# 256-column attention scores: two heads in one PSUM bank and one exponential

**Profiler page.** How to read it: one execution, slowest core, us unless ns; L and a number is a source line. 1 busy time by engine, 2 the same in 40 slices (tenths; PEclk the granted TensorE clock), 3 DMA queues, 4 the chain that set the end, 5 groups by cost and what they waited for, 6 DMA issues and landing times.

```text
span 756.2 us, 15447 instructions
## 1 busy us (share of the span) xinstructions
PE 727.9 (96%) x5290; PEld 512.6 (68%) x5290; DVE 683.6 (90%) x1989; ACT 507.7 (67%) x1022; POOL 261.1 (35%) x362
## 2 busy tenths in 40 slices
PE   6999999998999999999999999999999999999987
PEld 5787888787776555555555555555555687888876
DVE  5989999999699999999999999999984689989896
ACT  5544444414437999999999999999999734444441
POOL 2143435008742322323322223356245203443420
PEclk9999999999999999999999999999999999999999
DMA  9100000006963313433223433524322000000001
GB/s 322 59 1 0 1 1 1 1 2 208 280 212 75 74 21 74 97 82 78 48 45 78 90 81 102 125 52 89 85 68 53 13 5 0 1 29 1 29 1 55
DMA packets 28013, 49.87 MB, mean 66 GB/s; under 512 B 4896, under 2 KB 13248, under 8 KB 27424
## 3 DMA queue, kind: packets, MB, share of 16 engines
q1 hardware_dynamic: 27936, 48.90, 25.0%
HBM read 20.35 MB, written 14.88 MB: 47 GB/s over the span
## 4 chain that ended last, share of the span: by engine, by line
PE 60%; DVE 30%; ACT 3%; issue 3%; POOL 2%; DMA 1%; PEldq 0%; PEld 0%; DVEq 0%; POOLq 0%; ACTq 0%
PE att_o_ps L1612 14%; DVE att_scratch L1686 12%; PE att_s_ps L1596 11%; PE ffn_gate L218 8%; PE att_m_ps L1555 7%; PE ffn_up L218 7%; PE ffn_y_ps L364 6%; DVE ffn_hs L557 3%; DVE ffn_h L599 2%; PE out_y_ps L1276 2%; DVE ffn_xn L181 2%; DVE att_scratch L1683 1%; PE att_s_ps L1564 1%; DVE ffn_rank L543 1%; ACT q L1058 1%
## 5 line engine op out<-in xcount | busy, mean ns | idle before, releaser
L1739 ACT ACTIVATE att_probs<-att_s_ps 128x512 f32<-128x512 f32 x626 | 301.2, 576 | 13.5 <-PE att_s_ps L1596 9.4
L1686 DVE CUSTOM_DVE_ANT_0 att_scratch<-att_m_ps,att_causal 128x384 bf16<-128x384 f32 (+3 forms) x512 | 220.4, 486 | 9.3 <-PE att_m_ps L1555 7.9
L1555 PE MATMUL att_m_ps<-k,q 64*128 64x256 f32 (+3 forms) x768 | 204.8, 360 | 2.5 <-DVE att_maxima L1686 2.1
L1596 PE MATMUL att_s_ps<-q,k 64*128 64x512 f32 (+2 forms) x750 | 204.2, 381 | 0.1
L1596 PEld LDWEIGHTS att_s_ps<-q,k 64*128 64x128 f32 x750 | 117.8, 184 | 72.4 <-ACT att_probs L1739 52.4
L1612 PE MATMUL att_o_ps<-att_probs,att_vs 128*32 128x512 f32 (+3 forms) x1536 | 156.4, 496 | 0.1
L1791 POOL TENSOR_SCALAR_AFFINE_SELECT att_probs<-att_probs 128x512 f32<-128x512 f32 x128 | 80.2, 639 | 212.2 <-ACT att_probs L1739 212.2
L1555 PEld LDWEIGHTS att_m_ps<-k,q 64*128 64x128 f32 x768 | 120.2, 184 | 41.2 <-DVE att_maxima L1686 23.1
L664 POOL TENSOR_TENSOR ffn_hs_lo<-ffn_hs,ffn_hs_hi 128x512 fp32r<-128x512 f32 x48 | 76.6, 1620 | 107.0 <-ACT ffn_hs_hi L459 107.0
L488 ACT ACTIVATE ffn_a<-ffn_h 128x512 f32<-128x512 f32 x64 | 40.5, 632 | 103.2 <-DVE ffn_h L599 103.2
L1689 DVE TENSOR_REDUCE att_maxima<-att_m_ps 128x1 f32<-128x512 f32 x128 | 86.7, 687 | 2.5 <-PE att_m_ps L1555 0.6
(11 more groups left out here) (141 smaller groups left out, 1336.5 us busy)
## 6 DMA issues: line engine op xcount, KB each, us to landing
q_rows<-qkv_parts SPq DMA_DIRECT2D x16, 512.0 KB, 4.3
q<-q_rows SPq DMA_DIRECT2D x32, 256.0 KB, 4.5
q<-q SPq DMA_DIRECT2D x16, 512.0 KB, 4.6
k<-k_rows SPq DMA_DIRECT2D x16, 160.0 KB, 5.3
k_rows<-qkv_parts SPq DMA_DIRECT2D x8, 256.0 KB, 3.2
k<-k SPq DMA_DIRECT2D x16, 128.0 KB, 4.7
out_num<-att_sums SPq DMA_DIRECT2D x128, 16.0 KB
x<-in_x SPq DMA_DIRECT2D x1, 1536.0 KB, 11.4
```

What stands on the lines that cost most here:

```text
L1555: pe.matmul(m_ps[unit_bank(n)][:, COLUMNS[m]], q[g % 2][m_lane, t // TPC, h, t % TPC * P:(t % TPC + 1) * P], k[g % 2][m_lane, keys], start ...
L1596: last = pe.matmul(s_all[S_BANK["s", n]][:, at:at + w], k[g % 2][lane, kb * P:(kb + 1) * P], q[g % 2][lane, qc, h, q0:q0 + w], start=True, ...
L1686: dve.tensor_tensor_reduce(out=scratch[bank][:, at], in0=m_ps[bank][:, at], in1=causal[:, N - n:], scale=1.0, scalar=LOWEST, op0=ALU.add, ...
L1739: act.activation(probs[u % len(probs)][:, h, SPAN[u]], s_all[S_BANK["s", n]][:, SPAN[u]], ACT.Exp, scale=SCALE).then_inc(exp_done, 1)
```

**Timings so far.**

| | us |
|---|---|
| median of 3 runs | 757.62 |
| lowest, highest | 757.5, 759.47 |
| profiled execution, its own time | 758.07 |
| its span in the profile | 756.2 |
| TensorE busy, share of the span | 727.9, 96% |
| VectorE busy | 683.6, 90% |
| ScalarE busy | 507.7, 67% |
| GpSimd busy | 261.1, 35% |

**Task.**

```python
k_rep = jnp.repeat(k, KV_REPEAT, axis=1)
v_rep = jnp.repeat(v, KV_REPEAT, axis=1)
scores = jnp.einsum('bhqd,bhkd->bhqk', q, k_rep) / scale
scores = jnp.where((kpos > qpos)[None, None], -jnp.inf, scores)
attn = jax.nn.softmax(scores, axis=-1)
out = jnp.einsum('bhqk,bhkd->bhqd', attn, v_rep)
```

**Change tried.** In each chunk, the unit of 256 columns (`ends[2]`) is placed at column 0 and its scores are computed for two heads into one bank, columns 0 to 255 and 256 to 511; one exponential of 128x512 takes both. A group has 36 score steps in place of 40, and the counts that semaphores wait for follow. Value products, masks, maxima and the banks' number stay. The order strings lose four `s` per group.

```diff
-        S_UNITS += [(qc, [piece]) for piece in full + ends[:1]] + [(qc, [ends[2]]), (qc, [ends[1], joined])]
+        halved = (ends[2][0], ends[2][1], 2 * P, 0)
+        S_UNITS += [(qc, [piece]) for piece in full + ends[:1]] + [(qc, [halved]), (qc, [ends[1], joined])]
...
+    S_STEPS = [(u, heads) for u in range(SU)
+               for heads in (((0, 1), (2, 3)) if 2 * (SPAN[u].stop - SPAN[u].start) == N else ((0,), (1,), (2,), (3,)))]
+    SS = len(S_STEPS)
+    STEPS_TO = [sum(unit < u for unit, _ in S_STEPS) for u in range(SU + 1)]
...
     ORDER = ("sdsmsmvmssdsmmvdmsmssmvtsmdsmmssm"
-             "vsmmssmsvsmsmssmvsmsmsmsvsmsssmsm"
-             "smsvmssmssmvssmmsvtmsm")
+             "vsmmssmsvsmsmssmvsmsmsmsvmssmsmsm"
+             "svmssmssmvsmmsvtmm")
...
-    FIRST_HEADS = (AHEAD + LEAD_IN) * QPK
+    FIRST_HEADS = STEPS_TO[AHEAD + LEAD_IN]
...
     FIRST_ORDER = ("ssmdsmvmsssmmdsmvssmmsssmsmvtmsdm"
-                   "msdmsvmsmssmvsmsmsvmssmsmsvsssmms"
-                   "smsvtmsssmsmvsmssmvmsm")
+                   "msdmsvmsmssmvsmsmsvmssmsmvssmmssm"
+                   "svtmsssmsmvsmsmvmm")
     LAST_TWO = ("msdmsmsvsmssmvsdmstmssvsmsmmdssmv"
-                "mssmsmsvsmsdsmvsmssmsvsmssmmssssv"
-                "ssmsvssvtsssppsssssvsssssppssssvv"
-                "sssspppsssspvsssssvvsssssvvxvv")
+                "mssmsmsvsmsdsmvsmssmsvmsmmssssvss"
+                "msvssvtsppsssssvsssssppssssvvssss"
+                "pppsssspvssssvvssssvvxvv")
...
-            for kb, q0, w, at in pieces:
-                last = pe.matmul(s_all[S_BANK["s", n]][:, at:at + w], k[g % 2][lane, kb * P:(kb + 1) * P],
-                                 q[g % 2][lane, qc, h, q0:q0 + w], start=True, stop=True)
+            for i, h in enumerate(heads):
+                for kb, q0, w, at in pieces:
+                    last = pe.matmul(s_all[S_BANK["s", n]][:, i * width + at:i * width + at + w], k[g % 2][lane, kb * P:(kb + 1) * P],
+                                     q[g % 2][lane, qc, h, q0:q0 + w], start=True, stop=True)
...
-            act.activation(probs[u % len(probs)][:, h, SPAN[u]], s_all[S_BANK["s", n]][:, SPAN[u]], ACT.Exp,
-                           scale=SCALE).then_inc(exp_done, 1)
+            width = SPAN[u].stop - SPAN[u].start
+            scores = s_all[S_BANK["s", n]][:, SPAN[u].start:SPAN[u].start + len(heads) * width]
+            act.activation(probs[u % len(probs)][:, heads[0]:heads[-1] + 1, SPAN[u]],
+                           scores.rearrange("p (h q) -> p h q", h=len(heads)), ACT.Exp, scale=SCALE).then_inc(exp_done, 1)
```

More of the change, by code:

```diff
@@ L1317, in attention_programs @@
         joined = (ends[3][0], ends[3][1], P, 0)
-        S_UNITS += [(qc, [piece]) for piece in full + ends[:1]] + [(qc, [ends[2]]), (qc, [ends[1], joined])]
+        halved = (ends[2][0], ends[2][1], 2 * P, 0)
+        S_UNITS += [(qc, [piece]) for piece in full + ends[:1]] + [(qc, [halved]), (qc, [ends[1], joined])]
     SU = len(S_UNITS)
-    SPAN = [slice(min(at for *_, at in pieces), N) for _, pieces in S_UNITS]
+    SPAN = [slice(min(at for *_, at in pieces), max(w + at for _, _, w, at in pieces)) for _, pieces in S_UNITS]
     MASKS = [[at for kb, _, _, at in pieces if kb >= TPC * qc] for qc, pieces in S_UNITS]
     DIAGONAL = [u for u in range(SU) if MASKS[u]]
+    S_STEPS = [(u, heads) for u in range(SU)
+               for heads in (((0, 1), (2, 3)) if 2 * (SPAN[u].stop - SPAN[u].start) == N else ((0,), (1,), (2,), (3,)))]
+    SS = len(S_STEPS)
+    STEPS_TO = [sum(unit < u for unit, _ in S_STEPS) for u in range(SU + 1)]
     CHUNK_FIRST = [[q for q, _ in S_UNITS].index(qc) for qc in range(QC)]
@@ L1384, in attention_programs @@
     SPARES = (N, N, HALF)
-    FIRST_HEADS = (AHEAD + LEAD_IN) * QPK
-    assert [ORDER.count(kind) for kind in "smtvd"] == [SU * QPK, len(M_FILLS), QC, SU, PAIRS]
+    FIRST_HEADS = STEPS_TO[AHEAD + LEAD_IN]
+    assert [ORDER.count(kind) for kind in "smtvd"] == [SS, len(M_FILLS), QC, SU, PAIRS]
     assert FIRST_MAXIMA in FILL_FIRST
     FIRST_ORDER = ("ssmdsmvmsssmmdsmvssmmsssmsmvtmsdm"
-                   "msdmsvmsmssmvsmsmsvmssmsmsvsssmms"
-                   "smsvtmsssmsmvsmssmvmsm")
+                   "msdmsvmsmssmvsmsmsvmssmsmvssmmssm"
+                   "svtmsssmsmvsmsmvmm")
     LAST_TWO = ("msdmsmsvsmssmvsdmstmssvsmsmmdssmv"
-                "mssmsmsvsmsdsmvsmssmsvsmssmmssssv"
-                "ssmsvssvtsssppsssssvsssssppssssvv"
-                "sssspppsssspvsssssvvsssssvvxvv")
+                "mssmsmsvsmsdsmvsmssmsvmsmmssssvss"
+                "msvssvtsppsssssvsssssppssssvvssss"
+                "pppsssspvssssvvssssvvxvv")
     assert sorted(FIRST_ORDER) == sorted(ORDER) and LAST_TWO.count("p") == 2 * EARLY_PAIRS and LAST_TWO.count("x") == 1
@@ L1406, in steps @@
             if kind == "s":
-                n += (g * SU + AHEAD) * QPK
-                if FIRST_HEADS <= n < GROUPS * SU * QPK:
+                n += g * SS + STEPS_TO[AHEAD]
+                if FIRST_HEADS <= n < GROUPS * SS:
                     yield kind, n
@@ L1514, in attention_programs @@
     TRANSPOSED_AT = ALL_STEPS.index(("x", 0))
-    FIVE_FROM = max((LAST * SU + AHEAD) * QPK, next(n for kind, n in ALL_STEPS[RING_END:] if kind == "s"))
-    FIVE_HEADS = range(FIVE_FROM, next((n for kind, n in ALL_STEPS[TRANSPOSED_AT:] if kind == "s"), GROUPS * SU * QPK))
+    FIVE_FROM = max(LAST * SS + STEPS_TO[AHEAD], next(n for kind, n in ALL_STEPS[RING_END:] if kind == "s"))
+    FIVE_HEADS = range(FIVE_FROM, next((n for kind, n in ALL_STEPS[TRANSPOSED_AT:] if kind == "s"), GROUPS * SS))
     s_all = [*s_ps, *m_spare]
@@ L1584, in s_head @@
         def s_head(n):
-            g, u, h = n // (SU * QPK), n // QPK % SU, n % QPK
+            g, (u, heads) = n // SS, S_STEPS[n % SS]
             qc, pieces = S_UNITS[u]
-            if h == 0 and u == 0:
+            width = SPAN[u].stop - SPAN[u].start
+            if n % SS == 0:
                 pe.wait_ge(s_loaded[g % 2], 16 * 2 * (g // 2 + 1))
-            if h == 0 and u in CHUNK_FIRST:
+            if u in CHUNK_FIRST and n % SS == STEPS_TO[u]:
                 pe.wait_ge(shift_loaded[qc], 16 * SHIFT * (g + 1))
             wait_score_bank(pe, ("s", n))
-            lane = m_lane if g == LAST and u > CHUNK_FIRST[1] and h % 2 else s_lane
-            if lane is m_lane and (u, h) == (CHUNK_FIRST[1] + 1, 1):
+            lane = m_lane if g == LAST and u > CHUNK_FIRST[1] and heads in ((1,), (3,), (2, 3)) else s_lane
+            if lane is m_lane and (u, heads) == (CHUNK_FIRST[1] + 1, (1,)):
                 pe.wait_ge(last_shift_loaded, 16 * SHIFT)
-            for kb, q0, w, at in pieces:
-                last = pe.matmul(s_all[S_BANK["s", n]][:, at:at + w], k[g % 2][lane, kb * P:(kb + 1) * P],
-                                 q[g % 2][lane, qc, h, q0:q0 + w], start=True, stop=True)
+            for i, h in enumerate(heads):
+                for kb, q0, w, at in pieces:
+                    last = pe.matmul(s_all[S_BANK["s", n]][:, i * width + at:i * width + at + w], k[g % 2][lane, kb * P:(kb + 1) * P],
+                                     q[g % 2][lane, qc, h, q0:q0 + w], start=True, stop=True)
             last.then_inc(s_done, 1)
@@ L1606, in value_unit @@
                 pe.wait_ge(o_taken, QC * g + qc)
-            pe.wait_ge(exp_done, QPK * (n + 1))
+            pe.wait_ge(exp_done, g * SS + STEPS_TO[u + 1])
             if u in DIAGONAL:
@@ L1734, in exponentials @@
         def exponentials(n):
-            u, h = n // QPK % SU, n % QPK
-            if h == 0:
-                act.wait_ge(pv_done, n // QPK + 1)
+            g, (u, heads) = n // SS, S_STEPS[n % SS]
+            if n % SS == STEPS_TO[u]:
+                act.wait_ge(pv_done, g * SU + u + 1)
             act.wait_ge(s_done, n + 1)
-            act.activation(probs[u % len(probs)][:, h, SPAN[u]], s_all[S_BANK["s", n]][:, SPAN[u]], ACT.Exp,
-                           scale=SCALE).then_inc(exp_done, 1)
+            width = SPAN[u].stop - SPAN[u].start
+            scores = s_all[S_BANK["s", n]][:, SPAN[u].start:SPAN[u].start + len(heads) * width]
+            act.activation(probs[u % len(probs)][:, heads[0]:heads[-1] + 1, SPAN[u]],
+                           scores.rearrange("p (h q) -> p h q", h=len(heads)), ACT.Exp, scale=SCALE).then_inc(exp_done, 1)
         def take_gain(n):
@@ L1787, in mask @@
         def mask(g, u):
-            wait_apart(pool, exp_done, QPK * (g * SU + u + 1), passed)
+            wait_apart(pool, exp_done, g * SS + STEPS_TO[u + 1], passed)
             for at in MASKS[u]:
@@ L1819, in mask_behind @@
         def mask_behind(n):
-            g, u = n // (SU * QPK), n // QPK % SU
-            if n % QPK == QPK - 1 and u in DIAGONAL:
+            g, (u, _) = n // SS, S_STEPS[n % SS]
+            if n % SS == STEPS_TO[u + 1] - 1 and u in DIAGONAL:
                 mask(g, u)
@@ L1905, in group @@
             if g < LAST:
-                sp.wait_ge(s_done, QPK * SU * g)
```

(1 more changed line is left out.)

**Estimate beforehand.** It took VectorE's maxima and TensorE in turn to bound the attention stage, not ScalarE. A gain of 0.14 us per group over 16 groups, 2.2 us, gave 755.4 us, range 752.0 to 758.8 us.

**Outcome.** The edit cost 0.59% of the run time.

| | before | changed |
|---|---|---|
| median of 6 runs, us | 758.02 | 762.68 |
| lowest to highest, us | 757.5 to 759.47 | 761.13 to 764.7 |
| ratio, 95% interval | | 1.0059, 1.0042 to 1.0076 |
| span of the profiled execution, us | 756.2 | 762.9 |
| first to last value product, us | 234.5 to 600.2, 365.7 | 238.1 to 608.2, 370.1 |

The changed kernel is slower by 0.6%. The two spans differ by 6.7 us, but 3.6 us of it lie ahead of the first value product and aren't the change's (the profiled execution took 764.7 us, the longest of its six): in that one execution, in untouched feed-forward code, TensorE idled for 2 us and had a mean granted clock of 0.74 of the 2.4 GHz level from 60 to 64 us and of 0.83 from 64 to 68 us, where the execution of before had 1.00. The attention itself is longer by 4.4 us, and that is what the rest is about.

A forecast was written before the change was run, and what follows sets the result against it.

The forecast's parts named there:

- three nearly full engines: Attention stage, 370 to 420 us: VectorE busy 47.51 us, ScalarE 47.94 us and TensorE all 50 us.
- ScalarE wasn't on the path: Attention repeat of 22.7 us: the chain of waits alternates between VectorE's maxima and TensorE, without ScalarE.
- a pair of narrow exponentials: ScalarE in attention: merging a pair saves 0.05 us, at 0.27 us per narrow and 0.49 us per wide exponential.
- a forecast of 3.2 us: ScalarE's time saved by merging: 0.2 us per group over 16 groups, the ceiling if ScalarE set the pace.
- 0.14 us per group of gain: Attention groups: estimated gain from ScalarE's saving and TensorE's freer order together, 16 x 0.14 = 2.2 us.
- the last narrow scores come before the value product and not behind it: TensorE's order in a group: counted among the reorderings that help, inside the 0.14 us per group.
- VectorE's stretch: Run of VectorE's maxima, 408.49 to about 416.7 us: most edited order falls there, so the gain is small, perhaps none.
- lost overlap of two maxima products side by side: TensorE's array halves overlap less: about 0.22 us per group, 3.5 us, or 761.1 us; slower by over 0.3%: 0.17.

**Why the prediction was wrong.**

The main cause of the outcome is not the merging. It is where the group's last score step went. A group is the repeat of 22.7 us for one key head; below, u0 to u9 are the starts of its ten value products. With the last score step ahead of the last value product u9, the next one stands behind two maxima products. ScalarE, whose program takes the next exponential first and the copy of the output bank (where the value products add up) behind it, idles 0.75 us for those scores, and the copy starts 1.51 us after the small copy of the turned maxima (the shift copy) where it was 0.72 us. The next group's u0 needs the bank that the copy frees: TensorE pauses 0.56 us ahead of it. With the copy taken ahead of that exponential, and nothing else, the changed kernel went from 762.68 to 756.04 us, a ratio of 0.9965 to the kernel before. The same edit took the kernel before to 756.21 us, so with the copy first the change costs nothing that can be measured, while with the copy late it cost 4.66 us. With nothing merged and only the last score step moved ahead the kernel lost 7.6 us. With the copy taken first as well, two thirds of that loss went by the ratios (1.0095 to 1.0030) and half of it by the group's length (0.34 of 0.65 us); the rest is another wait, of 0.5 us for a free score bank ahead of u9, which the merged kernel doesn't have.

The late scores cost on TensorE and on ScalarE, and no run parts the two. The traces say how they share: from the shift copy to the end of the long run of exponentials ScalarE took 19.41 us before, 19.78 us in the changed kernel and 19.18 us there with the copy first, and the rest of the group took 3.31 to 3.35 us in all three. Of the 0.60 us between the last two, 0.48 us is the copy, from its start to the next instruction's, which now runs while ScalarE would idle. By this account the larger part of the cost is ScalarE's own idle time, though TensorE's pause is the part that the chain of waits shows; that is worked out from the traces and wasn't tried by itself.

Step by step, what the prediction said and what came:

- It held that a group of 22.7 us had three nearly full engines, and that ScalarE wasn't on the path. The fullness is right; the second half doesn't hold. The group's length follows ScalarE's stretch of some 19.4 us, as the numbers above show, and even in the kernel before an earlier copy gained 1.9 us (756.21 us), though the chain of waits there names TensorE and VectorE.
- It gave a pair of narrow exponentials (256 columns each) 0.05 us over a wide one (512 columns). The Trainium skill, Perfetto Trace Analysis, section "Optimizing Scalar/DVE Operations", puts ScalarE's overhead per instruction on PSUM at about 51 ns; 2 x 0.27 - 0.49 = 0.05 us from the timeline agrees. The 0.27 us were worked out with one step too many (22 exponentials have 21 steps from start to start, 17 wide and 4 narrow), but the trace has 0.28 us directly, from a narrow exponential at 416.84 us to the copy behind it at 417.12 us. ScalarE's busy time fell by 3.5 us over the span, for a forecast of 3.2 us. In elapsed time the pair saved less: the long run took 10.44 us with two merged exponentials where it took 10.50 us with four single ones, 0.03 us a pair.
- It took 0.14 us per group of gain. The parts of the group that the pause doesn't touch did get shorter, by 0.07 us (u0 to u6), 0.13 us (u6 to u7) and 0.02 us (u8 to u9), together 0.22 us. The sign is as forecast, but not all of it is the merging's: with nothing merged and the last step moved, u0 to u6 fell by more, from 13.52 to 13.33 us. With the copy first in both, the merged kernel's group is shorter by 0.10 us.
- The step that failed is the one that counted it as a gain that "the last narrow scores come before the value product and not behind it". It looked at what TensorE needs from that step, and not at what ScalarE's program hangs on it. The step was the trigger of the output bank's copy. Its price, 3.37 - 2.76 = 0.61 us per group from u9 to the next u0, is missing from the sum; with the 0.22 us given back it leaves 0.39 us a group, where 0.14 us of gain had been forecast.
- It saw most of the edited order in VectorE's stretch, "where time taken from ScalarE or TensorE gives nothing". True for time taken away; a wait added elsewhere in the group still counts once it is longer than the time that VectorE has to spare. VectorE's share of the chain of waits fell from 30% of the span to 20%.
- Its way to a slower kernel was lost overlap of two maxima products side by side, 761.1 us. The number came near and the mechanism is not the one: the kernel of 756.04 us has the same products side by side, and no run shows the 0.22 us a group that it counted for them.
- The range ended at 758.8 us, 3.9 us short of the measured median; no term of the sum stood for a wait made new by the reordering.

Is the merging itself worth anything? With the copy first in both, the merged kernel took 756.04 us and the single one 756.21 us, which can't be told apart; their groups take 22.52 and 22.62 us. In the merged one the chain of waits from 396 to 420 us is TensorE's alone:

```profile
by line: PE att_o_ps L1619 38.0%; PE att_m_ps L1560 31.1%; PE att_s_ps L1603 27.3%; PE att_s_ps L1569 4.0%; issue 0.3%; PE att_m_ps L1580 0.3%
```

Merging takes no columns from TensorE, and with the wait gone it has little left to give. Where banks that ScalarE has yet to free hold TensorE up it gives more: with the last step moved ahead and the copy late, single steps took 765.78 us and merged ones 762.68 us, since two merged steps ahead of the value product fit the free banks and four single ones don't (1.31 us for 1.84 us from u8 to u9). The same page and section of the Trainium skill says that larger grouped operations can improve throughput "if the engine is saturated". ScalarE was busy 47.94 of 50 us here, and grouping alone gave 0.10 us in a group of 22.62 us, so the trace agrees in sign, and the gain is small.

The merging also has a small price where a wide exponential stands ahead of the copy: with the last merged step put back behind the value product the kernel took 759.51 us, and u0 to u6 was 0.29 us longer than in the kernel before. Taking the copy first as well gave 0.35 us back there, but 0.25 us were lost from u9 to u0: the copy pushed back the exponential that frees a score bank, and the score step in front of u0 waited 0.34 us for it. That kernel took 759.33 us, a ratio of 0.9987 to the kernel before (0.9970 to 1.0005).

**What to carry to other kernels.**

When a step is moved or dropped in one engine's order, look in every other engine's program for what is tied to that kind of step: here the copy that frees an accumulation bank was "behind the next exponential", and an edit of TensorE's order moved it by 0.8 us. A copy that frees a bank for the next product is best tied to the product that fills the bank, and placed ahead of work that may have to wait. It isn't free: what stands behind it frees banks too, and it came 0.49 us later here (417.60 to 418.09 us). Idle time that the profile books as "issue" on a product that has a wait in the code can be that wait, as the 0.56 us were here: compare the product's start with the ends of everything it waits for.

**What wasn't expected of the hardware.**

In the kernel before the first value product started 0.28 us after the copy's end (417.99 and 417.71 us), and an earlier copy still gained 1.9 us, all of it later in the group. From the copy at 394.40 us to 413.09 us ScalarE has no gap over 0.12 us, so what stands ahead of this stretch delays all of it, whoever waits at its start. In the kernel before, ScalarE idled 0.17 us for the narrow scores ahead of the copy; with the copy first it doesn't, and the stretch from the shift copy on is 0.12 us shorter (19.29 for 19.41 us), beside a group that is 0.10 us shorter.
